# A graph layer on one core: edge ranking in four segments and small pieces, query pair products as squares of sums, scatters waited for in pairs

## The diff under test

Ranking works on four segments (64, 128, 128, 96), each in 17 pieces: five groups of 5 buckets, their totals, the offsets, five corrections, four sums, and the rows. The pieces of segment 1 and most of segment 2 stand between the tiles of pass 1, the rest between the rounds of the attention steps. The grouped tables grow from 488 to 512 tiles.

The pair products are made as (a + b)^2: the pattern matrix `turn` holds the sum of the turned and the untouched pattern, so TensorE writes a + b for each pair, ScalarE squares three of four banks, and VectorE copies the fourth and multiplies it. The replica copies and the fifth turn of a step fall away. The a^2 and b^2 terms are taken out once, by a correction `fold` of the weights of the squared queries, and the moments' weights are halved. The normalised x of pass 1 is made on ScalarE instead of VectorE. GpSimd waits once for each pair of scatters, for the pair that is four pairs back, where before it waited for each scatter on the one four back.

```diff
-    SEGS = (96, 160, 160)
+    SEGS = (64, 128, 128, 96)
+    GB = 5
+    PIECES = 17
...
+                    if j == SEG0[1] - CH // 2:
+                        pool.wait_ge(prep_step, 3)
                     if j % CH == CH // 2 and 1 <= c < NCH - 1:
                         lanes_of(c + 1)
-                    wait(pool, scattered[j % LANES], 16 * (j // LANES))
+                    lane = scattered[j // 2 % LANES]
+                    if j % 2 == 0:
+                        wait(pool, lane, 32 * (j // (2 * LANES)))
                     pool.indirect_dma_start(out=grouped[s], out_offset=bass.IndirectOffsetOnAxis(ap=addr[:, j:j + 1], axis=0),
-                                            in_=edges_w[:, c % 2, j % CH * RW:j % CH * RW + RD], in_offset=None).then_inc(scattered[j % LANES], 16)
+                                            in_=edges_w[:, c % 2, j % CH * RW:j % CH * RW + RD], in_offset=None).then_inc(lane, 16)
...
+            def xn_of(t):
+                if not inside(t):
+                    return
+                wait(act, xT_ps, t - 1)
+                act.wait_ge(rstd_ready, t // XC + 1)
+                act.activation(xn[:, t % 2, :], x_res[:, t, :], ACT.Identity, bias=shift[:, t:t + 1],
+                               scale=rstd[:, t:t + 1]).then_inc(xn_ready, 1)
...
-            def rep_out(i):
-                if not 0 <= i < ND:
-                    return
-                wait(act, rep_ps, i + 1)
-                wait(act, prod_ready, QC * (i - 1))
-                for g in range(2):
-                    z = act.activation(reps[i % 2][:, g, 0:2 * wide_of(i)], bank(4 + g, 128, 0, 2 * wide_of(i)), ACT.Copy)
-                z.then_inc(rep_ready[0], 1)
+            def squares(i, c):
+                w = wide_of(i)
+                wait(act, turn_ps, QC * i + c + 1)
+                wait(act, y_ps, QC * i + c - 1)
+                for g in range(GH - 1):
+                    z = act.activation(phT[c % 2][:, g, 0:2 * w], bank(4 + g, 128, 0, 2 * w), ACT.Square)
+                z.then_inc(sq_ready[0], 1)
...
+                squares(i, 0)
                 q_out(i + 1)
+                squares(i, 1)
                 n_out(i + 1)
+                squares(i, 2)
                 q2_out(i + 1)
-                rep_out(i + 1)
+                squares(i, 3)
                 den_out(i)
...
-            def copies(i):
-                if not 0 <= i < ND:
-                    return
-                wait(pe, qh_ready, i + 1)
-                wait(pe, prod_ready, QC * (i - 1) + QC - 1)
-                turns(i, 0).then_inc(rep_ps, 1)
-
             def turn_of(i, c):
-                if c == QC - 1:
-                    for k in range(2):
-                        wait(pe, rep_ready[k], min(i + 2, ND))
-                if i == 0 and c == 0:
-                    for k in range(2):
-                        wait(pe, rep_ready[k], 1)
-                wait(pe, prod_ready, QC * i + c)
+                if c == 0:
+                    wait(pe, qh_ready, i + 1)
+                for k in range(2):
+                    wait(pe, sq_ready[k], QC * i + c)
                 turns(i, 1 + c).then_inc(turn_ps, 1)
...
+            pe.wait_ge(weights_step, 3)
+            for c in range(QC):
+                z = pe.transpose(bank(3, 128, c * 128, (c + 1) * 128), turn[:, (1 + c) * 128:(2 + c) * 128], ident[:, :])
+            z.then_inc(fold_ps, 1)
+            pe.wait_ge(foldT_ready, 1)
+            for a in range(2):
+                for c in range(QC):
+                    z = mm(bank(3, 128, a * 128, (a + 1) * 128), lhsT=foldT[:, c * 128:(c + 1) * 128], rhs=mq[:, a, c, :],
+                           start=(c == 0), stop=(c == QC - 1))
+            z.then_inc(fold_ps, 1)
             pe.wait_ge(w_loaded, 16 * LATE)
             for i in range(ND):
                 turn_of(i, 0)
                 y_of(i - 1, QC - 1)
-                if i == 0:
-                    pe.wait_ge(weights_step, 3)
                 queries(i + 1)
                 turn_of(i, 1)
                 lengths(i + 1)
+                if i == 0:
+                    pe.wait_ge(weights_step, 4)
                 linear(i)
                 y_of(i, 0)
                 turn_of(i, 2)
                 scales(i + 1)
                 forms(i)
                 y_of(i, 1)
-                copies(i + 1)
+                turn_of(i, 3)
                 dens(i)
                 y_of(i, 2)
                 den_spread(i)
-                turn_of(i, 3)
                 proj(i - 1)
...
-            def rank_a(s):
+            def bucket_group(s, g):
 
                 n_ = SEGS[s]
-                one, run = bucket_view(in_bucket, n_), bucket_view(so_far, n_)
-                link(v.tensor_tensor(one, node_t[:, SEG0[s]:SEG0[s + 1]].unsqueeze(1).to_broadcast([128, T, n_]),
-                                     bucket_f[:, :].unsqueeze(2).to_broadcast([128, T, n_]), ALU.is_equal))
-                link(v.tensor_tensor_scan(so_far[:, 0:T * n_], ones[:, 0:1].to_broadcast([128, T * n_]), in_bucket[:, 0:T * n_], 0.0,
-                                          ALU.mult, ALU.add))
-                link(v.tensor_copy(ends[:, :], run[:, :, n_ - 1]))
-                v.tensor_copy(tots[:, 0:1], ends[:, 0:1])
-                link(v.tensor_tensor(tots[:, 1:T], ends[:, 1:T], ends[:, 0:T - 1], ALU.subtract))
+                z = slice(g * GB, (g + 1) * GB)
+                link(v.tensor_tensor(bucket_view(in_bucket, n_)[:, z, :], node_t[:, SEG0[s]:SEG0[s + 1]].unsqueeze(1).to_broadcast([128, GB, n_]),
+                                     bucket_f[:, z].unsqueeze(2).to_broadcast([128, GB, n_]), ALU.is_equal))
+                link(v.tensor_tensor_scan(so_far[:, g * GB * n_:(g + 1) * GB * n_], ones[:, 0:1].to_broadcast([128, GB * n_]),
+                                          in_bucket[:, g * GB * n_:(g + 1) * GB * n_], 0.0, ALU.mult, ALU.add))
+
+            def group_totals(s):
+
+                link(v.tensor_copy(ends[:, :], bucket_view(so_far, SEGS[s])[:, :, SEGS[s] - 1]))
+                e_, t_ = [a.rearrange("p (g b) -> p g b", b=GB) for a in (ends[:, :], tots[:, :])]
+                v.tensor_copy(t_[:, :, 0:1], e_[:, :, 0:1])
+                link(v.tensor_tensor(t_[:, :, 1:GB], e_[:, :, 1:GB], e_[:, :, 0:GB - 1], ALU.subtract))
                 v.sem_inc(tots_ready)
...
+            def sum_buckets(s, j0, j1):
+
+                run = bucket_view(so_far, SEGS[s])
+                link(v.tensor_reduce(line[:, j0:j1], run[:, :, j0:j1].rearrange("p b j -> p j b"), AX.X, ALU.add))
...
+            def rank(s, k0, k1):
+
+                for k in range(k0, min(k1, PIECES)):
+                    if k < 5:
+                        bucket_group(s, k)
+                    elif k == 5:
+                        group_totals(s)
+                    elif k == 6:
+                        rank_b(s)
+                    elif k < 12:
+                        rank_c(s, (k - 7) * GB, (k - 6) * GB)
+                    elif k < 16:
+                        sum_buckets(s, (k - 12) * SEGS[s] // 4, (k - 11) * SEGS[s] // 4)
+                    else:
+                        rows_of(s)
...
+            take_starts(0)
+            rank(0, 6, 12)
 
             def x_scales(c):
 
                 v.wait_ge(std_ready, c + 1)
                 here = slice(c * XC, (c + 1) * XC)
-                v.reciprocal(rstd[:, here], rstd[:, here]).then_inc(rstd_ready, 1)
+                link(v.reciprocal(rstd[:, here], rstd[:, here]))
+                v.tensor_tensor(shift[:, here], neg_mean[:, here], rstd[:, here], ALU.mult).then_inc(rstd_ready, 1)
 
             x_scales(0)
...
+                if t == 5 or t == 22:
+                    take_starts(1 if t == 5 else 2)
                 keys(t - 1, 1 - u)
-                if t == RANK:
-                    rank_a(1)
-                if t == RANK + 1:
-                    rank_c(1, 0, T // 2)
-                if t == RANK + 2:
-                    rank_c(1, T // 2, T)
-                    rank_d(1)
-            xn_of(0, 0)
+                if 1 <= t <= 3:
+                    rank(1, 2 * t - 2, 2 * t)
+                if 5 <= t <= 9:
+                    rank(1, 2 * t - 4, 2 * t - 2 if t < 9 else PIECES)
+                if t == 12:
+                    patterns()
+                if 15 <= t <= 20:
+                    rank(2, t - 15, t - 14)
+                if 22 <= t <= 25:
+                    rank(2, t - 16, t - 15)
...
-            def products(i, c):
+            def squares(i, c):
                 w = wide_of(i)
                 wait(v, turn_ps, QC * i + c + 1)
-                if c == 0:
-                    for k in range(2):
-                        wait(v, rep_ready[k], i + 1)
                 wait(v, y_ps, QC * i + c - 1)
-                for g in range(GH):
-                    z = v.tensor_tensor(phT[c % 2][:, g, 0:2 * w], bank(4 + g, 128, 0, 2 * w), reps[i % 2][:, g, 0:2 * w], ALU.mult)
-                z.then_inc(prod_ready, 1)
```

(148 more changed lines are left out.)

43 lines of the change are left out of this document (15 added, 28 removed).

## The computation

```python
xn = layernorm(x)                                   # x is 3125 x 256
# graph part: edge features are averaged by their src node
sums   = segment_sum(edge_attr, src, 3125)          # edge_attr is 53125 x 64
agg    = sums / maximum(counts, 1)[:, None]
gnn    = relu(concat([xn, agg, u[batch]]) @ W1 + b1) @ W2 + b2
# attention with a second order kernel, 8 heads of 32
qn, kn = normalize(q) * (scale * temperature), normalize(k) * scale
kv_mod = einsum('hni,hnj,hne->hije', kn, kn, v1 / N)          # v1 = [1, v]
y = 0.5 * einsum('hni,hnj,hije->hne', qn, qn, kv_mod) + scale**2 * (qn @ kv) + scale**4 * vsum
mix = (y[..., 1:] / y[..., :1]) @ Wproj.T + bproj
x = x + gnn + mix
x = x + moe(layernorm(x))                           # 8 experts, the best 2 of each row
```

## The kernel as it stood

| | |
|---|---|
| median of 3 executions | 985.35 us (984.18 to 990.36) |
| the profiled execution | 986.34 us, span 984.6 us |
| TensorE busy | 804.5 us (82%) |
| VectorE busy | 686.0 us (70%) |
| ScalarE busy | 272.3 us (28%) |
| GpSimd busy | 577.7 us (59%) |
| chain that ended last | TensorE 62%, VectorE 28%, DMA 3% |
| pass 1's steady part | from 111.91 us on, one tile in 7.5 us, to about 256 us |
| attention loop | about 264 to 575 us |
| first and last scatter issued | 32.2 and 622.7 us |
| aggregation's tile products | 583.43 to 690 us |

### One profiled run, no edit

The page is one execution under the profiler, slowest core; times in us unless marked ns, Lnnn a source line. Parts: engine busy times, 40 slices in busy tenths (PEclk is TensorE's granted clock), DMA queues, the critical chain, the costliest instruction groups (busy, mean ns, idle before and its releaser), DMA issues.

```text
span 984.6 us, 17033 instructions
## 1 busy us (share of the span) xinstructions
PE 804.5 (82%) x5529; PEld 575.6 (58%) x5530; DVE 686.0 (70%) x1380; ACT 272.3 (28%) x808; POOL 577.7 (59%) x594
## 2 busy tenths in 40 slices
PE   1568799999888585999999989999799943999930
PEld 0234455555544352555555569999698832999920
DVE  8799988887467778676767756666577773555524
ACT  3221444533212011121221100000244522666620
POOL 3576776667778877757777778400304578444420
PEclk9998899999899788899999989999799965999975
DMA  9287329423321112112222257767334433444459
GB/s 328 76 275 232 107 76 349 136 70 96 106 54 49 46 52 52 54 48 56 56 74 54 55 183 212 204 189 238 107 83 118 135 122 97 121 133 126 124 142 275
DMA packets 113559, 125.78 MB, mean 128 GB/s; under 512 B 70189, under 2 KB 90260, under 8 KB 111171
## 3 DMA queue, kind: packets, MB, share of 16 engines
q1 hardware_dynamic: 89488, 81.90, 29.0%
q0 software_dynamic: 18400, 29.93, 9.3%
q10 hardware_dynamic: 5586, 12.87, 4.1%
HBM read 63.95 MB, written 61.76 MB: 128 GB/s over the span
## 4 chain that ended last, share of the span: by engine, by line
PE 62%; DVE 28%; DMA 3%; issue 3%; ACT 2%; POOL 1%; ACTq 0%; SPq 0%; DVEq 0%; POOLq 0%
PE ps L1267 11%; PE ps L1131 6%; PE ps L1370 5%; PE ps L1381 5%; DVE r2t L1592 4%; PE ps L1030 4%; PE ps L1063 4%; PE ps L1044 4%; PE ps L1295 3%; PE ps L1203 3%; DVE r2t L1534 2%; DMA r2t<-expert_outputs 2%; DVE r L1420 2%; PE ps L1159 2%; DVE r L1453 2%
## 5 line engine op out<-in xcount | busy, mean ns | idle before, releaser
L702 POOL DMA_INDIRECT grouped_edges<-r,addr x416 | 433.9, 1043 | 175.3 <-issue 102.9
L1592 DVE TENSOR_TENSOR r2t<-ps,r2t 128x500 f32<-128x500 f32 (+1 forms) x208 | 122.4, 651 | 85.5 <-PE ps L1131 85.1
L1534 DVE TENSOR_TENSOR r2t<-ps,r 125x4096 f32<-125x4096 f32 x25 | 110.4, 4414 | 0.0
L1267 PEld LDWEIGHTS ps<-r 128*125 128x125 f32 x976 | 106.6, 189 | 0.4 <-issue 0.4
L1267 PE MATMUL ps<-r 128*125 128x100 f32 x976 | 106.8, 273 | 0.0
L1131 PE MATMUL ps<-r 32*128 32x500 f32 (+1 forms) x520 | 74.8, 645 | 35.4 <-DVE r2t L1592 28.8
L1687 DVE TENSOR_TENSOR r<-r,lane_p 128x1000 f32<-128x1000 f32 x61 | 73.2, 1202 | 32.8 <-PE ps L1267 32.8
L721 POOL DMA_INDIRECT routed_rows<-r,row_idx x50 | 49.8, 995 | 69.2 <-ACT r L923 44.7
L733 POOL DMA_INDIRECT expert_outputs<-r x56 | 54.5, 972 | 56.0 <-DVE r L1869 51.8
L1370 PE MATMUL ps<-r 128*128 128x128 f32 x448 | 61.1, 281 | 0.7 <-ACT r L958 0.6
L1295 PE MATMUL ps<-w2s,r 128*125 128x256 f32 x200 | 51.3, 403 | 7.7 <-ACT r L903 7.7
(11 more groups left out here) (270 smaller groups left out, 1390.8 us busy)
## 6 DMA issues: line engine op xcount, KB each, us to landing
r<-grouped_edges SPq DMA_DIRECT2D x61, 320.0 KB, 3.4
grouped_edges<-r SPq DMA_DIRECT2D x18, 1040.0 KB, 14.6
r<-in_edge_attr SPq DMA_DIRECT2D x26, 512.0 KB, 4.3
r<-routed_rows SPq DMA_DIRECT2D x56, 129.0 KB, 2.1
grouped_edges<-r,addr POOLq DMA_INDIRECT x416, 2.2
r<-hpre_rows SPq DMA_DIRECT2D x25, 250.0 KB, 2.7
hpre_rows<-r ACTq DMA_DIRECT2D x12, 500.0 KB
r2t<-in_ew SPq DMA_DIRECT2D x4, 1024.0 KB, 10.7
```

Of the source, the lines that this page charges most:

```text
L702: pool.indirect_dma_start(out=grouped[s], out_offset=bass.IndirectOffsetOnAxis(ap=addr[:, j:j + 1], axis=0), in_=edges_w[:, c % 2, j % CH ...
L1267: m = mm(ps[0:P, bass.ds(BANK + col, FW)], lhsT=where_p[:, q % 2, k, :], rhs=rows_w[:, q % ROWS_IN, k * RD:k * RD + FW], start=False, stop ...
L1534: v.tensor_tensor(phi[:, u, :, :, :], kb.unsqueeze(2).to_broadcast([P, H, OFF, D]), turned(u), ALU.mult).then_inc(phi_ready, 1)
L1592: z = v.tensor_tensor(phT[c % 2][:, g, 0:2 * w], bank(4 + g, 128, 0, 2 * w), reps[i % 2][:, g, 0:2 * w], ALU.mult)
```

## Timing with the edit

Run time went down by 2.4%.

The changed kernel takes 962.64 us (median of 8 runs, 958.82 to 966.1), and the kernel before took 984.91 us beside it. The ratio is 0.976, with a 95% interval of 0.974 to 0.979. It is faster, by 22 us, where 49 us were forecast, and it lies just above the range of 914 to 962 us.

What follows compares the result with a forecast made beforehand. The attention loop was to carry the gain, TensorE's own order setting its step. 985 - 23 (steps) - 30 (ranking) - 14 (pass 1) + 8 (ranking, folding) + 5 (aggregation) = 931, plus 5 for waits: 936 us, range 914 to 962.

Steps and rivals of the forecast that it cites:

- ended with slack before the aggregation wanted the last segment: Scatters into the aggregation: at 1043 ns each plus gaps, fewer waits and an earlier start keep them finishing in time.
- from 21.3 to 19.5 us: Attention loop: one step shortens this much with one turn fewer and shorter waits; 13 steps save 23 us.
- the 38 us that ranking had cost inside the loop: Attention loop: small ranking pieces mostly fit VectorE's slack, about 8 us stay, so 30 us are saved.
- 14 us less some 8 for ranking and folding: Pass 1: smaller first segment, xn on ScalarE, second segment cut up save 14 us; third segment's ranking and folding cost 8.
- 23, 30 and 14 less 8: Savings in us: attention steps 23, ranking in the loop 30, pass 1 14, less 8 for third-segment ranking and folding.
- The aggregation's growth: Aggregation: 1024 tile products for 976, at 0.109 us each, add 5 us.
- its 931 us: Whole kernel: the forecast's sum, 985 - 23 - 30 - 14 + 8 + 5, before the allowance for waits.
- the 5 us added "for waits that come up in turn": Whole kernel: allowance on top of the 931 us sum, giving 936 us.
- The strongest way to a slower end: Attention loop: queued ScalarE squares stretch steps to 25.5 us, kernel near 1005 us; chance of over 1% slower 0.03.

## Looking back

### Why the forecast of 936 us was too low

**The main cause.** The change shortened the attention by 79 us, more than the 59 that were forecast, and 47.1 us of that were lost again as one new wait of TensorE: the aggregation's start hung on the scatters. With 112 of the 416 scatters left out (the kernel then sums incomplete rows), the changed kernel took 916.3 us and TensorE went from the attention into the aggregation without a hole; with all of them it took 962.6 us. In the kernel before, two chains ended some 4 us apart: the attention allowed the aggregation's first product at 583.4 us, and the scatters would have allowed it at about 580 us (first load of grouped rows at 572.9 us, and 7 us from there to the first product). After, the attention is over at 503 us, and the scatters allow the first product at 552.5 us. The gain is thus set by the slower chain. That chain needed the change in its waits: with the scatters waiting for the one four back again, the last of them started at 621.7 us, as before (622.7), and the changed kernel took 990.7 us, no faster than the one before. With the new waits alone in the kernel before, it took 985.7 us, also no faster, since there the attention held the start.

**The step that failed** was the sentence that the scatters "ended with slack before the aggregation wanted the last segment" and would stay so. The last scatter was not the event that mattered first. The first load of grouped rows needs more than its own segment: SyncE runs its queue in order, and the last load of edge features stands in front of it and waits until scatter 384 of 416 has landed. The reading that shows it was there before: the last edge load was issued at 572.31 us, the first load of grouped rows at 572.85 us. Moving the last two edge loads to ScalarE's queue took the first product from 552.5 to 514.2 us and the kernel to 940.0 us, so this is shown and not only argued.

It is also not all of it. In that run TensorE waited 11.8 us again, this time for the last segment itself, whose last scatter started at 607.7 us: with the earlier start the slack before the last segment was gone too. Nor could better waits alone bring the stream's end in front of the attention's. At 1.26 us from scatter to scatter, 416 take 524 us, and they start at 29 us, so by this estimate the stream would end at about 553 us without any wait, 50 us behind the attention; the changed kernel's last scatter starts at 592.6 us.

**The terms that were right or under-sized.** Without the product against a replica a step of the attention was to fall from 21.3 to 19.5 us. It fell to 19.1 us: two steps lie between these rows of the changed kernel's timeline (the queries' products of a step).

```profile
414.22 1.96 PE L1120 MATMUL ps<-r,wqkv 128*128 128x250 f32 x8
...
452.38 1.96 PE L1120 MATMUL ps<-r,wqkv 128*128 128x250 f32 x8
```

A square of 500 columns took 594 ns on ScalarE in the mean, about as the copy of the same shape before (585 ns), and TensorE's own order set the step: its turns waited 0.4 us in all. Of the 38 us that ranking had cost inside the loop, 8 were to stay. Hardly more than 1 did: two steps took 19.7 and 19.6 us while ranking ran, the other full ones of the steady part 19.1. The stretch from the first query products to the end of the attention fell from 326 us (256.3 to 582.0) to 257 us (246.1 to 503.0), by 69 us where 53 were forecast. Small pieces between two rounds fit into the 2 to 3 us in which VectorE waits for TensorE's turn. Pass 1 ended 10 us earlier, where 14 us less some 8 for ranking and folding were forecast. In all the attention ended 79 us earlier, and the forecast's own terms for it (23, 30 and 14 less 8) make 59. The 20 us between them changed nothing in the measured time: with an attention 59 us shorter the first product could have stood at about 524 us, still in front of the 552.5 us that the scatters allowed.

The aggregation's growth was to cost 5 us and cost 7.8: 1024 products and not 976 are 5.2 us at 0.109 us each, and the run without the late scatters, 112.5 us, shows this nearly bare. The other 2.6 us are the clock behind the 47 us hole: in the aggregation's first 5 us it was at 1.2 GHz, after TensorE had stood idle, and 23 matmuls started there instead of 48.

**The sum, mended.** 984.6 us less 79 for the attention and 8 more for the aggregation would be 914 us; the run with fewer scatters took 916.3 (its profiled execution had a span of 911.6). Then 47 us are lost to the scatters: 961, and the changed kernel's span is 961.8. In the forecast's terms, its 931 us less 20 for the attention, 3 more for the aggregation and 47 for the wait make 961; the 5 us added "for waits that come up in turn" stood in the place of those 47. The half that was forecast well was not the half that set the end.

**Why the pairing counts.** "One wait a pair" and "for the pair four pairs back" are two changes, and the runs show a gain for the second alone. A wait that is met costs nothing that the trace shows: in the changed kernel the gap between two scatters is 0.30 to 0.31 us in front of scatters with a wait and without one. With one wait a pair but for the pair two back, the kernel took 1008.0 us and the waits on landed scatters rose to 79.1 us; with single waits four back, 49.7 us; with pairs four back, 8.2 us. The Trainium skill says on its page "DMA: Bandwidth & Descriptors", section "Anatomy of one DMA — SWDGE (gpsimd) path", that most of the fixed 2 us of a transfer is the receipt of the write in its target, heaviest in HBM, and that the semaphore comes behind it. The trace agrees on the size: in the kernel before, the scatters whose landing it gives took 2.2 us from issue to landing in the middle and 8.2 us at the most (the changed kernel's trace gives none). But 2 us alone would not explain the waits, since four scatters back are 5 us and eight are 10 us. It is the few late landings that are waited for: with single waits four back, 22 of the 416 scatters waited clearly longer than the 0.30 us gap, the longest 6.6 us; with pairs four back, 2 did. What makes a landing late was not tested.

The strongest way to a slower end that the forecast named, ScalarE's squares stretching a step to 25.5 us, did not come up: ScalarE was busy for 25 of 50 us in the loop.

### What to carry to other kernels

Before you shorten the longest chain, find where the next one joins it, and read the time of that join on both sides: here 583 and about 580 us, so only some 4 us of a 79 us gain were sure. Look for that join in the queue that issues the loads, too: a load whose own data has long been ready can stand behind one that waits for the end of another stage. And where a stream of small transfers reuses its buffers or semaphores, widen the distance of the wait; saving waits brought nothing here. The latest landings set the distance that is needed, not the middle one.

### What the runs showed of the hardware that was not expected

In these traces a VectorE operation on two tensors in SBUF, a scan or a plain comparison, holds up GpSimd's indirect scatters. In the kernel before, a scatter that started during the 8.49 us scan lasted 7.74 us and ended 0.8 us behind it. One that ran beside a 4.42 us product with one of its two inputs in PSUM (L1534) lasted 0.95 us, as any other (timeline of the kernel before, 55 to 75 us):

```profile
55.71 4.42 DVE L1534 TENSOR_TENSOR r2t<-ps,r 125x4096 f32<-125x4096 f32 x1
...
59.24 0.95 POOL L702 DMA_INDIRECT grouped_edges<-r,addr  x1 [0.30 <-issue]
...
60.04 4.32 DVE L1418 TENSOR_TENSOR r<-node_t,bucket_f 128x4000 bf16<-128x4000 f32 x1
...
61.99 3.20 POOL L702 DMA_INDIRECT grouped_edges<-r,addr  x1 [1.80 <-DMA grouped_edges<-r,addr]
...
64.39 8.49 DVE L1420 TENSOR_TENSOR_SCAN r<-ones,r 128x4000 f32<-128x4000 f32 x1
...
65.91 7.74 POOL L702 DMA_INDIRECT grouped_edges<-r,addr  x1 [0.73 <-DMA grouped_edges<-r,addr]
```

With the last two edge loads moved to ScalarE's queue, a scatter lasted 1.45 us for 0.96 beside the aggregation's comparisons of 1.20 us, and the stream went at 1.75 us and not 1.26, in step with the comparisons. This accounts for a part of what the smaller pieces of ranking brought: no scatter of the changed kernel lasted more than 2.08 us.

The Trainium skill, on its page "SBUF — State Buffer", section "Who interferes with whom", says that a VectorE instruction with two inputs in SBUF contends with a GpSimd instruction that reads SBUF, that the contention is an exclusive lock, and that the order of issue decides who blocks. The rows agree, the 7.74 us scatter above all, and so does the 0.95 us one beside the product with an input in PSUM. The same section infers that `tensor_tensor` does not hold up the making of descriptors; for these indirect scatters, whose rows are addressed from a tensor in SBUF, the measurement says otherwise, at least for the instruction that issues them: that is what lasted 7.74 and 1.45 us. Which part of its work was held up, the trace does not show.
